# Six x buffers instead of four in the attention stage of an adaLN + MoE block, with three x loads issued together

## The chip, the cores and the metric

The kernel runs on one core of a Trainium2 chip. The metric is the device time of one execution in microseconds (us). Before the change it was 1169.64 us, the median of three runs (1169.14 to 1172.21). The profile is of one more execution.

The core has five engines with an instruction queue each: TensorE (PE; PEld is its weight load), VectorE (DVE), ScalarE (ACT), GpSimd (POOL) and SyncE (SP). Sixteen DMA engines move data for all of them; here SP and POOL issue every transfer. An engine takes its instructions in order and waits where a semaphore has not reached its count.

## The reference, cut to what matters

`x` is 16 batches of 512 tokens with 256 features, fp32.

```python
mod = (silu(c) @ wmod).reshape(16, 6, 1, 256)          # sa, ca, ga, sb, cb, gb
ga, gb = sign * max(|.|, 0.25)
h = layernorm(x) * (1 + ca) + sa
q, k, v = split(h @ Wqkv + bqkv); q, k = q/|q|, k/|k|
attn = (q * sum_tokens(k * v)) @ Wout + bout
x = x + ga * attn
h = layernorm(x) * (1 + cb) + sb
# MoE: 8192 tokens, 8 experts, top-2, capacity 1024 tokens for each (expert, choice)
for choice in (0, 1):
    rows of h for each expert -> gelu(rows @ w1[e]) @ w2[e], times the softmax weight
x = x + gb * (moe + bias)
```

## The kernel before, in words

There are two stages. The first, `attend_and_route`, goes through the 16 batches. One batch is 128 partitions x 4 rows x 256 features (512 KB). It does the first layer norm, the attention, the second layer norm and the routing, and stores x after attention to the output. POOL then scatters the normalized rows with an indirect DMA to `expert_in`, a DRAM tensor of 16 segments (8 experts x 2 choices) of 1024 rows. The second stage, `experts`, reads `expert_in` in 32 blocks of 512 rows and runs the two expert matmuls on them. Every product is built of three passes over fp32r high and low parts.

Rows of `expert_in` that no token fills must be zero and bear a token number out of range. So the whole tensor is filled first: 16 stores of 1040 KB (`store_zeros(z)`, line 293). SP issues four of them (z = 0 to 3) early, seven (4 to 10) after the modulation rows are in DRAM, and five (11 to 15) behind batch 0. The scatter of batch 0 (line 381, POOL) waits for stores 0 to 7 and that of batch 1 for 8 to 15.

The first stage is a software pipeline written out by hand: for each step n from -3 to 17 each engine goes through a fixed list of parts, each for batch n + offset. What matters here:

- SP, `load_x(m)` (line 277): the load of x for batch m into one of the buffers of `xt` (tile `xt`), semaphore `x_in`. It waits for `x1_ready` of the batch that used this buffer last.
- SP, `store_x1(m)` (line 287): the store of x after attention, semaphore `x1_out`. `load_gates(m)` (line 282): the broadcast gates of batch m.
- SP, `ahead(n)`: `store_x1(n)`, the load of x four batches later, `load_gates(n + 2)`, and for n = 0 the fill's last five stores.
- DVE, `norm1_stats` (line 819): statistics of x(m), in step m - 3. It waits for `x_in`. In the same step follow `kv_tile(0)` (line 875) of batch m - 2, the low half of h (line 866), the other kv tiles, and `attended` (line 921), the x after attention, of batch m - 3. `gated_weights` (line 902) of batch m - 2 ends the step's part that PE needs for its next output product.
- DVE, `attended(m)` also waits for the store of x1(m - 1), because `x1` has one buffer, and for `xg_in`, the add of the gated bias to xt(m).
- POOL, in step n: `bias_added(n - 1)` (line 393; it waits for the store of x1(n - 1)), `x_gated(n + 1)` (line 400, an accumulating DMA onto `xt`), row labels, and `scatter(n - 1)`, eight indirect DMAs.
- PE, `kv_tiles` (lines 629 to 634): the k and v product in two PSUM banks; a bank is free once DVE's kv tile has read it.

Step 2, for example, holds the statistics of batch 5, the kv tiles of batch 3 and `attended(2)`.

Of the kernel before, what the change touches and what calls it, by code (L numbers as in the profile page):

```python
# [9 lines left out]
U32 = mybir.dt.uint32  # L10
# [4 lines left out]
P = 128  # L15
B, T, D = 16, 512, 256
J = T // P
C = D // P
E, K = 8, 2
# [6 lines left out]
RW = D + 4  # L26
# [10 lines left out]
def adaln_moe_kernel(nc, x, Wqkv, bqkv, Wout, bout, router_w, w1, w2, ffn_bias, cond, wmod, out):  # L37
# [8 lines left out]
    with ExitStack() as whole, ExitStack() as first, ExitStack() as second:  # L46
# [9 lines left out]
        def sem(name):  # L56
# [6 lines left out]

        sb, ps = memory(first)
        front, done = attend_and_route(nc, sb, ps, sem, x_rows, Wqkv, bqkv, Wout, bout, router_w, ffn_bias, cond,
                                       wmod, gates_dram, out_rows, expert_in, ident, w1, w2, w1_raw, w2_raw)
        first.close()
# [49 lines left out]

def attend_and_route(nc, sb, ps, sem, x_rows, Wqkv, bqkv, Wout, bout, router_w, ffn_bias, cond, wmod,
                     gates_dram, out_rows, expert_in, ident, w1, w2, w1_raw, w2_raw):
    ZROWS, XDEEP, GDEEP = 8, 4, 4  # L120

    cond_sb = sb("cond_sb", [B, D])
    silu_c = sb("silu_c", [B, D])
# [47 lines left out]
    q_hi = sb("q_hi", [P, C, T], F32R)  # L171
    q_lo = sb("q_lo", [P, C, T], F32R)
    q_sq = sb("q_sq", [P, C, T])
    qln = sb("qln", [P, J])
    rq = sb("rq", [P, J])
    wo_g = sb("wo_g", [P, C, D])
    wo_hi = sb("wo_hi", [P, C, D], F32R)
    wo_lo = sb("wo_lo", [P, C, D], F32R)
    x1 = sb("x1", [P, J, D])
    h2 = sb("h2", [P, 2, J, RW])  # L180
    row = sb("row", [P, 2, J * K], U32)
    st2 = sb("st2", [P, J, 6])
    mv2 = sb("mv2", [P, J, 2])
    ln2 = sb("ln2", [P, J])
# [60 lines left out]
    def after(engine, name, count):  # L245


        if not isinstance(count, int):
            engine.wait_ge(s[name], count)
        elif count > 0:  # L250
            engine.wait_ge(s[name], min(count, B))
# [17 lines left out]
    def sync(sp):  # L269
        sp.dma_start(cond_sb[:, :], cond).then_inc(cond_in, 16)  # L270

        def gate_rows_of(m):
            return gates_dram[m * GATES:(m + 1) * GATES, :].unsqueeze(0)

        def load_x(m):
            after(sp, "x1_ready", m - XDEEP + 1)
            sp.dma_start(xt[:, m % XDEEP], x_rows[m]).then_inc(x_in[m % XDEEP], 16)

        def load_gates(m):
            after(sp, "h2_ready", m - GDEEP + 1)  # L280
            after(sp, "wog_ready", m - GDEEP + 1)
            sp.dma_start(gates[:, m % GDEEP], gate_rows_of(m)[:, CB:GA + 1]
                         .broadcast_to([P, 3, D])).then_inc(gates_in[m % GDEEP], 16)

        def store_x1(m):
            after(sp, "x1_ready", m + 1)
            sp.dma_start(out_rows[m], x1[:, :, :]).then_inc(x1_out, 16)

        zero_rows = expert_in.rearrange("(s z q r) d -> z s q r d", s=K * E, z=ZSTORES, r=ZROWS)

        def store_zeros(z):
            to = zero_rows[z]
            sp.dma_start(to, zeros[:, :, :]).then_inc(zeros_out[z // (ZSTORES // 2)], 16)

        wmod_rows = wmod.rearrange("(c p) n -> p c n", p=P)
        sp.dma_start(wmod_sb[:, :, 0:2 * D], wmod_rows[:, :, 0:2 * D]).then_inc(wmod_in, 16)
        load_x(0)
        sp.dma_start(wqkv_sb[:, :, :], Wqkv.rearrange("(c p) n -> p c n", p=P)).then_inc(wqkv_in, 16)
        sp.dma_start(bkv_f[0:48, :], bqkv[D:3 * D].unsqueeze(0).broadcast_to([48, 2 * D])).then_inc(bqkv_in, 16)
        sp.dma_start(wmod_sb[:, :, 2 * D:6 * D], wmod_rows[:, :, 2 * D:6 * D]).then_inc(wrest_in, 16)  # L300
        sp.dma_start(bias_rows[:, 0, :], ffn_bias[0, 0:1, :].broadcast_to([B, D])).then_inc(bias_in, 16)
        sp.dma_start(bias_rows[:, 1, :], bout.unsqueeze(0).broadcast_to([B, D])).then_inc(bias_in, 16)
        load_x(1)
        with nc.allow_non_contiguous_dma(reason="256 values, once"):
            sp.dma_start(bq_in[:, :], bqkv[0:D].rearrange("(c p) -> p c", p=P)).then_inc(small_in, 16)
        sp.dma_start(wout_sb[:, :, :], Wout.rearrange("(c p) n -> p c n", p=P)).then_inc(small_in, 16)
        sp.dma_start(router_sb[:, :, :], router_w.rearrange("(c p) n -> p c n", p=P)).then_inc(small_in, 16)
        load_x(2)
        sp.wait_ge(s["zeros_ready"], 2)
        for z in range(0, 4):  # L310
            store_zeros(z)

        sp.wait_ge(s["gates_ready"], 1)
        by_batch = gates_dram.rearrange("(b g) d -> b g d", g=GATES)
        sp.dma_start(by_batch[:, 0:4], gate_rows[:, 0:4]).then_inc(gates_out, 16)
        for g, at in WIDE.items():
            sp.dma_start(by_batch[:, at:at + J], gate_rows[:, g].unsqueeze(1).broadcast_to([B, J, D])
                         ).then_inc(gates_out, 16)
        sp.wait_ge(gates_out, 48)
        for m in (0, 1):  # L320
            load_gates(m)
        load_x(3)
        for z in range(4, 11):
            store_zeros(z)

        def ahead(n):
            if n < B:
                store_x1(n)
            if n + 4 < B:
                load_x(n + 4)  # L330
            if n + 2 < B:
                load_gates(n + 2)
            if n == 0:
                for z in range(11, ZSTORES):
                    store_zeros(z)

        for n in range(B - 4):
            ahead(n)

        sp.dma_start(w1_raw[:, :, :], w1[0].rearrange("(c p) f -> p c f", p=P)).then_inc(first_w_in, 16)  # L340
        sp.dma_start(w2_raw[:, :, :], w2[0].rearrange("(c p) d -> p c d", p=P)).then_inc(first_w_in, 16)
        for n in range(B - 4, B):
            ahead(n)

        sp.wait_ge(x1_out, 16 * B)
# [733 lines left out]

    ends = Ends(first_w_in, s["rank_done"], s["shares_ready"], s["h2_ready"], x1_out, biased_out, scattered)  # L1080
    return Engines(sync, gpsimd, scalar, tensor, vector), ends


# [315 lines left out]
```

## Time and profile before

| | |
|---|---|
| runs | 1169.14, 1169.64, 1172.21 us |
| profiled execution | 1170.49 us, of it span 1168.7 us |
| PE busy | 1101.6 us (94%) |
| DVE, ACT, POOL busy | 614.9, 558.0, 623.4 us |
| chain that ended last | PE 86%, DVE 8%, DMA 2% |
| bytes moved by DMA | 161.53 MB |

Busy time is the time in which an engine has an instruction in work. The chain that ended last is followed back from the last instruction: each step names the work that released the next one. The page cuts the span into 40 slices of 29.2 us. Its first three, in tenths of busy time, are 6, 8, 9 for PE and 8, 9, 9 for the DMA engines, with 310, 330 and 307 GB/s. The 28 slices from about 350 us on are mostly those of the second stage.

### The profile page before, as it was taken

What the parts mean: (1) busy time and instruction counts of PE and PEld (TensorE: products, weight loads), DVE (VectorE), ACT (ScalarE), POOL (GpSimd) and SP (SyncE); (2) the same over time, 40 slices, a digit from 0 to 9 for tenths busy, and PEclk for the clock granted to TensorE, in tenths of its full rate; (3) what the DMA queues carried; (4) which work ended last, traced back from release to release, by engine and by line L of the source; (5) the groups of instructions that cost most, each with busy time, mean ns of one, the idle gap of its engine ahead of it and who ended that gap; (6) DMA issues with size and microseconds to landing.
All of it is one profiled execution on the core that took longest, in us unless ns stands there. A gap on an engine that the chain in (4) does not pass through costs nothing.

```text
span 1168.7 us, 19266 instructions
## 1 busy us (share of the span) xinstructions
PE 1101.6 (94%) x7158; PEld 982.5 (84%) x7158; DVE 614.9 (53%) x1519; ACT 558.0 (48%) x901; POOL 623.4 (53%) x661
## 2 busy tenths in 40 slices
PE   6897999999996299999999999999999999999995
PEld 4786888888886289999999999999999999999995
DVE  7476888888876245334434434434434543444332
ACT  4575767676753264345334434434444434443430
POOL 1023545354555732747557557575574664755744
PEclk9998999999996599999999999999999999999998
DMA  8995675766855623324323422432432432322311
GB/s 310 330 307 150 156 202 151 180 178 154 256 138 134 213 69 125 101 85 133 120 78 107 154 86 90 166 105 72 152 117 77 142 110 89 104 79 78 102 56 69
DMA packets 55581, 161.53 MB, mean 138 GB/s; under 512 B 11317, under 2 KB 19976, under 8 KB 53440
## 3 DMA queue, kind: packets, MB, share of 16 engines
q0 software_dynamic: 29184, 83.40, 26.1%
q1 hardware_dynamic: 26304, 76.91, 18.8%
q8 instruction: 57, 0.93, 0.3%
q14 instruction: 36, 0.29, 0.1%
HBM read 101.61 MB, written 67.83 MB: 145 GB/s over the span
## 4 chain that ended last, share of the span: by engine, by line
PE 86%; DVE 8%; DMA 2%; issue 2%; ACT 1%; POOL 0%; SPq 0%; DVEq 0%; POOLq 0%
PE ps_y L1290 10%; PE ps_y L1292 10%; PE ps_y L1291 10%; PE ps_h L1276 10%; PE ps_h L1278 10%; PE ps_h L1277 10%; PE ps_s L672 3%; PE ps_x L1262 2%; PE ps_s L704 2%; DVE x L921 2%; PE ps_kv L629 2%; DMA xt<-in_L_attn_x 2%; PE ps_kv L630 2%; PE ps_qo L685 2%; PE ps_kv L631 1%
## 5 line engine op out<-in xcount | busy, mean ns | idle before, releaser
L1332 DVE TENSOR_TENSOR g_lo<-g,g_hi 128x1024 fp32r<-128x1024 f32 x128 | 156.9, 1226 | 412.4 <-ACT g_hi L1237 412.4
L1233 ACT ACTIVATE g<-ps_h 128x1024 f32<-128x1024 f32 x128 | 131.5, 1027 | 415.0 <-PE ps_h L1278 415.0
L1290 PE MATMUL ps_y<-w_hi,g_hi 128*128 128x256 f32 x1024 | 291.6, 285 | 0.7 <-issue 0.7
L1292 PE MATMUL ps_y<-w_hi,g_lo 128*128 128x256 f32 x1024 | 288.5, 282 | 0.0
L1291 PE MATMUL ps_y<-w_lo,g_hi 128*128 128x256 f32 x1024 | 287.9, 281 | 0.0
L1187 POOL DMA_INDIRECT out_dram<-y,ids x128 | 136.6, 1067 | 208.7 <-DVE y L1350 174.8
L381 POOL DMA_INDIRECT expert_in<-h,row x128 | 135.5, 1059 | 170.0 <-DVE h L961 94.1
L1276 PE MATMUL ps_h<-xT_hi,w_hi 128*128 128x512 f32 x512 | 203.3, 397 | 2.5 <-DVE xT_lo L1314 2.5
L1278 PE MATMUL ps_h<-xT_hi,w_lo 128*128 128x512 f32 x512 | 202.9, 396 | 0.0
L1277 PE MATMUL ps_h<-xT_lo,w_hi 128*128 128x512 f32 x512 | 202.4, 395 | 0.0
L1290 PEld LDWEIGHTS ps_y<-w_hi,g_hi 128*128 128x128 f32 x1024 | 192.9, 188 | 4.9 <-issue 0.8
L1291 PEld LDWEIGHTS ps_y<-w_lo,g_hi 128*128 128x128 f32 x1024 | 193.1, 189 | 4.3
L1292 PEld LDWEIGHTS ps_y<-w_hi,g_lo 128*128 128x128 f32 x1024 | 192.6, 188 | 0.0
L1180 POOL DMA_INDIRECT so_far<-out_dram,ids x128 | 146.4, 1144 | 63.3 <-issue 36.7
L1172 POOL DMA_INDIRECT gb<-gates_dram,ids x128 | 154.6, 1208 | 38.5 <-issue 33.8
L1237 ACT ACTIVATE g_hi<-g 128x1024 fp32r<-128x1024 f32 x128 | 135.7, 1060 | 4.1
L1278 PEld LDWEIGHTS ps_h<-xT_hi,w_lo 128*128 128x128 f32 x512 | 96.9, 189 | 22.8
L1276 PEld LDWEIGHTS ps_h<-xT_hi,w_hi 128*128 128x128 f32 x512 | 96.9, 189 | 19.9 <-issue 2.8
L1277 PEld LDWEIGHTS ps_h<-xT_lo,w_hi 128*128 128x128 f32 x512 | 97.3, 190 | 17.2
L1343 DVE SCALAR_TENSOR_TENSOR y<-ps_y,share,gb 128x256 f32<-128x256 f32 x128 | 61.3, 479 | 16.0 <-PE ps_y L1292 16.0
L629 PE MATMUL ps_kv<-wqkv_hi,hT_hi 128*128 128x512 f32 x128 | 56.0, 437 | 13.7 <-DVE kv L875 13.5
L1262 PE MATMUL ps_x<-ident,xin 128*128 128x128 f32 x256 | 34.0, 277 | 20.8 <-DMA xin<-expert_in 20.8
(174 smaller groups left out, 1684.7 us busy)
## 6 DMA issues: line engine op xcount, KB each, us to landing
expert_in<-zeros SPq DMA_DIRECT2D x16, 1040.0 KB, 15.6
xin<-expert_in SPq DMA_DIRECT2D x32, 520.0 KB, 3.7
w_raw<-in_L_ffn_w SPq DMA_DIRECT2D x16, 1024.0 KB, 6.3
xt<-in_L_attn_x SPq DMA_DIRECT2D x16, 512.0 KB, 6.2
xt<-gates_dram POOLq DMA_DIRECT2D x16, 512.0 KB, 9.6
out_dram<-x SPq DMA_DIRECT2D x16, 512.0 KB, 5.2
out_dram<-gates_dram POOLq DMA_DIRECT2D x16, 512.0 KB, 7.5
gates<-gates_dram SPq DMA_DIRECT2D x16, 384.0 KB, 6.5
```

The lines of the kernel that those rows point to most:

```text
L381: pool.indirect_dma_start(out=expert_in, out_offset=bass.IndirectOffsetOnAxis(ap=at, axis=0), in_=h2[:, par, j], in_offset=None, bounds_ch ...
L1172: pool.indirect_dma_start(out=gb[:, m % 2, j], out_offset=None, in_=gates_dram, in_offset=index(m, j, SEL)).then_inc(gb_in[m % 2], 16)
L1180: pool.indirect_dma_start(out=so_far[:, m % 2, j], out_offset=None, in_=out_flat, in_offset=index(m, j, TOK), bounds_check=B * T - 1, oob_ ...
L1187: pool.indirect_dma_start(out=out_flat, out_offset=index(m, j, TOK), in_=y[:, m % 2, j], in_offset=None, bounds_check=B * T - 1, oob_is_er ...
L1237: act.activation(g_hi[:, m % 2, 2 * q:2 * q + 2], g[:, q % 2], ACT.Copy).then_inc(ghi_ready, 1)
L1276: pe.matmul(to, w1_hi[:, w, c, fs], xT_hi[:, par, c], start=(c == 0), stop=False)
L1277: pe.matmul(to, w1_hi[:, w, c, fs], xT_lo[:, par, c], start=False, stop=False)
L1278: last = pe.matmul(to, w1_lo[:, w, c, fs], xT_hi[:, par, c], start=False, stop=(c == C - 1))
L1290: pe.matmul(to, g_hi[:, par, f, rows], w2_hi[:, w, f], start=(f == 0), stop=False)
L1291: pe.matmul(to, g_hi[:, par, f, rows], w2_lo[:, w, f], start=False, stop=False)
L1292: last = pe.matmul(to, g_lo[:, par, f, rows], w2_hi[:, w, f], start=False, stop=(f == FC - 1))
L1332: dve.tensor_tensor(g_lo[:, m % 2, 2 * q:2 * q + 2], g[:, q % 2], g_hi[:, m % 2, 2 * q:2 * q + 2].bitcast(F32), ALU.subtract).then_inc(glo ...
```

## The change

`xt` and its two groups of semaphores get six buffers (`XDEEP` 4 -> 6). The loads of x for batches 3, 4 and 5 are issued together, ahead of the fill's stores 4 to 10. In `ahead(n)` the load is that of batch n + 6. The tiles `h2` and `row` are placed further forward in the on-chip memory; nothing else of them changes.

```diff
-    ZROWS, XDEEP, GDEEP = 8, 4, 4
+    ZROWS, XDEEP, GDEEP = 8, 6, 4
...
     q_sq = sb("q_sq", [P, C, T])
+    h2 = sb("h2", [P, 2, J, RW])
+    row = sb("row", [P, 2, J * K], U32)
...
     x1 = sb("x1", [P, J, D])
-    h2 = sb("h2", [P, 2, J, RW])
-    row = sb("row", [P, 2, J * K], U32)
...
         for m in (0, 1):
             load_gates(m)
-        load_x(3)
+        for m in range(3, XDEEP):
+            load_x(m)
         for z in range(4, 11):
             store_zeros(z)
...
         def ahead(n):
             if n < B:
                 store_x1(n)
-            if n + 4 < B:
-                load_x(n + 4)
+            if n + XDEEP < B:
+                load_x(n + XDEEP)
```

SP's queue from the modulation rows to batch 2, in the kernel before (`L277` is an x load, `L293` a store of the fill, `L287` the store of x1, `L282` the gates, `x7` seven of the same in a row):

```order
L317 DMA gates_dram<-gate_rows 16x4x256 x2
L282 DMA gates<-gates_dram 128x768 x2
L277 DMA xt<-in_L_attn_x 128x1024
L293 DMA expert_in<-zeros 16x8x2080 x7
L287 DMA out_dram<-x 128x1024
L277 DMA xt<-in_L_attn_x 128x1024
L282 DMA gates<-gates_dram 128x768
L293 DMA expert_in<-zeros 16x8x2080 x5
L287 DMA out_dram<-x 128x1024
L277 DMA xt<-in_L_attn_x 128x1024
L282 DMA gates<-gates_dram 128x768
```

The same place after the change:

```order
L317 DMA gates_dram<-gate_rows 16x4x256 x2
L282 DMA gates<-gates_dram 128x768 x2
L277 DMA xt<-in_L_attn_x 128x1024 x3
L293 DMA expert_in<-zeros 16x8x2080 x7
L287 DMA out_dram<-x 128x1024
L277 DMA xt<-in_L_attn_x 128x1024
L282 DMA gates<-gates_dram 128x768
L293 DMA expert_in<-zeros 16x8x2080 x5
L287 DMA out_dram<-x 128x1024
L277 DMA xt<-in_L_attn_x 128x1024
L282 DMA gates<-gates_dram 128x768
```

The x load behind the first store of x1 was that of batch 4 and is now that of batch 6; the one behind the second was batch 5's and is now batch 7's. The loads of batches 4 and 5 stand in the row of three. At the other end of the first stage, where SP passes batches 9 to 12, the difference is (`-` before, `+` after; `L340`/`L341` are the first expert's weights, whose lines move by one):

```order
 L282 DMA gates<-gates_dram 128x768
 L287 DMA out_dram<-x 128x1024
-L277 DMA xt<-in_L_attn_x 128x1024
 L282 DMA gates<-gates_dram 128x768
 L287 DMA out_dram<-x 128x1024
-L277 DMA xt<-in_L_attn_x 128x1024
 L282 DMA gates<-gates_dram 128x768
-L340 DMA w_raw<-in_L_ffn_w 128x2x1024
-L341 DMA w_raw<-in_L_ffn_w 128x8x256
+L341 DMA w_raw<-in_L_ffn_w 128x2x1024
+L342 DMA w_raw<-in_L_ffn_w 128x8x256
```

The x loads end two batches earlier. The other engines have the same instructions in the same order.

## Rows read from the trace of the kernel before

**Rows 1.** The page, part 4: the chain that ended last, by engine.
```profile
PE 86%; DVE 8%; DMA 2%; issue 2%; ACT 1%; POOL 0%; SPq 0%; DVEq 0%; POOLq 0%
```
**Rows 2.** The chain, 84 to 110 us: start us, us, what.
```profile
78.53 13.96 DMA xt<-in_L_attn_x
...
97.66 0.43 PE ps_kv L629
...
98.59 0.23 PE ps_kv L629
```
**Rows 3.** Waits, 0 to 480 us: total us, times, longest us.
```profile
DVE st L819 <- DMA xt<-in_L_attn_x: 6.8, 2, 6.1
```
**Rows 4.** DVE in order of time: start us, us, line, operation, [idle before <- releaser].
```profile
65.75 1.40 DVE L819 BATCH_NORM_STATS2 st<-xt 128x6 f32<-128x256 f32 x4
...
76.45 1.66 DVE L921 SCALAR_TENSOR_TENSOR x<-ps_qo,rq,xt 128x256 f32<-128x256 f32 x4 [1.19 <-PE ps_qo L687]
...
92.52 1.41 DVE L819 BATCH_NORM_STATS2 st<-xt 128x6 f32<-128x256 f32 x4 [6.08 <-DMA xt<-in_L_attn_x]
...
104.63 1.66 DVE L921 SCALAR_TENSOR_TENSOR x<-ps_qo,rq,xt 128x256 f32<-128x256 f32 x4 [1.19 <-PE ps_qo L687]
...
109.93 0.88 DVE L902 SCALAR_TENSOR_TENSOR wo_g<-wout_sb,kv_cols,gates 128x256 f32<-128x256 f32 x2
...
125.14 1.66 DVE L921 SCALAR_TENSOR_TENSOR x<-ps_qo,rq,xt 128x256 f32<-128x256 f32 x4 [1.08 <-PE ps_qo L687]
```
**Rows 5.** SP's issues in order of time.
```profile
29.37 5.77 SPq L293 DMA_DIRECT2D expert_in<-zeros  x7
57.52 0.35 SPq L287 DMA_DIRECT2D out_dram<-x  x1
...
59.22 7.39 SPq L293 DMA_DIRECT2D expert_in<-zeros  x5
78.14 0.35 SPq L287 DMA_DIRECT2D out_dram<-x  x1
...
80.55 2.39 SPq L282 DMA_DIRECT2D gates<-gates_dram  x1
```
**Rows 6.** Line 293, the fill's stores issued from 63 to 66 us.
```profile
L293 SPq DMA_DIRECT2D expert_in<-zeros x2: 2391/2458/2524, 61.7 to 64.1; - x2
...
DMA to landing us min/median/max: 21.0/22.9/24.9
```
**Rows 7.** Line 277, an x load issued at 106.7, after the fill.
```profile
DMA to landing us min/median/max: 4.4/4.4/4.4
```
**Rows 8.** PE in order of time, the first matmul behind the wait.
```profile
94.30 0.79 PE L629 MATMUL ps_kv<-wqkv_hi,hT_hi 128*128 128x512 f32 x1 [6.39 <-DVE kv L875]
```
**Rows 9.** Two windows: us, five engines' busy (count), PEclk, DMA share, GB/s.
```profile
45.00:50.00 5.00, 3.71 (x16) 2.53 (x15) 5.00 (x16) 3.12 (x12) 0.00 (x0) 1.00 1.00 421
95.00:100.00 5.00, 5.00 (x29) 3.88 (x27) 3.00 (x11) 2.20 (x8) 0.00 (x0) 0.70 0.97 139
```
**Rows 10.** Line 400, x_gated(2), issued by POOL at 61.5 us.
```profile
DMA to landing us min/median/max: 21.5/21.5/21.5
```
**Rows 11.** Line 287, the store of x1(1) issued at 78.14: issue to landing.
```profile
DMA to landing us min/median/max: 12.2/12.2/12.2
```
**Rows 12.** Line 282, the gates of batch 3 issued at 80.55.
```profile
DMA to landing us min/median/max: 13.9/13.9/13.9
```
**Rows 13.** POOL in order of time, x_gated(3).
```profile
93.03 1.30 POOL L400 DMA_DIRECT2D xt<-gates_dram  x1
```
**Rows 14.** PE in order of time around batches 14 and 15.
```profile
344.34 1.93 PE L672 MATMUL ps_s<-ones_f,q_sq 128*128 128x1 f32 x16
...
349.04 1.84 PE L662 MATMUL ps_m<-rk,kv 128*128 128x1 f32 x16
...
359.18 3.55 PE L672 MATMUL ps_s<-ones_f,q_sq 128*128 128x1 f32 x16
...
367.65 0.31 PE L687 MATMUL ps_qo<-wo_hi,q_lo 128*128 128x256 f32 x1
```

## The prediction

> **What bounds the kernel now.** I read the chain that ended last first. It lies on PE for 86% of the span and on DVE for 8%; DMA has 2% of it [rows 1]. The change touches neither an instruction of PE nor one of DVE, so it can only win or lose where a transfer is in the chain, or a matmul that is slow because of one. The chain in order of time shows where: between 78 and 92 us one x load stands in it for 13.96 us, and kv matmuls follow [rows 2]. The list of waits says how often such a thing happens: DVE's statistics waited for an x load twice, 6.8 us in all, and 6.1 of them at once [rows 3]. The other is 0.7 us.
>
> DVE in order of time then shows the place. At 92.52 the statistics of batch 5 start after 6.08 us of idleness, released by the x load [rows 4]. SP had issued that load at about 78.5, right behind the store of x1(1), and both stood behind the last five stores of the fill, of which the last was issued at about 64.1 and landed 24.9 us later, at 89.0 [rows 5, 6]. The x load landed at 78.53 + 13.96 = 92.49. A load of the same size after the fill takes 4.4 us [rows 7].
>
> **What the stall costs.** The wait of 6.08 us is not the whole price. Step 1 runs from its statistics at 65.75 to `attended(1)` at 76.45, 10.70 us. Step 2 runs from 92.52 to 104.63, 12.11 us, for the same instructions [rows 4]. The 1.41 us between them are PE's. It had no free PSUM bank while DVE stood still, idled 6.39 us [rows 8], and came back with matmuls that take 0.43 us where they take 0.23 a moment later [rows 2]; the granted clock is 0.70 in that window, a mix of the two levels of 1.2 and 2.4 GHz, and 1.00 at 45 to 50 us [rows 9].
>
> The sum by periods: `attended` starts at 76.45, 104.63 and 125.14. The step with the stall takes 28.18 us and the next 20.51. Between them lie 7.67 us; by the two terms it is 6.08 + 1.41 = 7.49. I take 7.6, between the two.
>
> The Trainium skill (TensorE: Matmul & The Clock Gate, Terms) prices such a stretch as the throttled time times one half. By it the slow stretch here, 94.30 to about 98.1, would cost 1.9 and the sum would be 8.0. The trace gives 1.41, since part of the step does not wait for PE, and the measurement decides.
>
> **The change, part by part.**
>
> The loads of batches 4 and 5 now go out at about 29.4 and 29.9, right behind that of batch 3. Batch 5's data are wanted on DVE at about 92.52 - 6.08 = 86.4, over 50 us later. This wait goes, all of it. What is late next in step 2? DVE goes on to the kv tile, and PE has its banks back 6 us earlier. The step is then bound as step 1 and step 3 are, by the chain of DVE and PE, where `attended` waits 1.19 and 1.08 us for PE [rows 4]. `attended(2)` should start at 104.63 - 7.6 = 97.0.
>
> The same two loads push everything behind them on SP's ring back. They are 1.05 MB. At the 421 GB/s of the busy stretch [rows 9] that is 2.5 us; each as long as a load that runs alone, 2 x 4.4 = 8.8 us [rows 7]. A cost below zero is excluded, since no byte less stands ahead of the fill. I take 2.5, because the stretch in question is the busy one. The load of batch 6 takes the place of batch 4's and batch 7's that of batch 5's, so nothing more is added. What stands behind, with its need after the gain:
>
> - The store of x1(0): issued at 57.52, while the first part of the fill ends at about that time [rows 5]. POOL waits for it and then issues `x_gated(2)` at 61.5, which lands at 83.0 [rows 10]. With 2.5 it lands at 85.5, with 8.8 at 91.8; wanted at 97.0. Hidden.
> - SP's own issue of the last five stores ends at 66.6 [rows 5]; with 8.8 at 75.4. It is wanted again at 78.1. Hidden.
> - The store of x1(1): lands at 78.14 + 12.2 = 90.3 [rows 5, 11]. `attended(2)` needs it. With 2.5 it lands at 92.8, with 8.8 at 99.1, against 97.0. Hidden by 4.2 us in my case; at the far bound it costs 2.1.
> - POOL waits for the same store ahead of `x_gated(3)`, which it issued at 93.0 [rows 13]. By the slowest such transfer, 21.5 us [rows 10], it lands at 115 in my case, wanted by `attended(3)` at 125.14 - 7.6 = 117.5 [rows 4]. Hidden.
> - The gates of batch 3: land at 80.55 + 13.9 = 94.5 [rows 5, 12]. `gated_weights(3)` needs them at 109.93 - 7.6 = 102.3 [rows 4]. With 2.5 they land at 97.0, with 8.8 at 103.3, which is behind the store's 2.1 and adds nothing to it.
> - The last stores of the fill: 89.0 + 2.5 = 91.5. The scatter of batch 1 wants them when its rows are ready, which is behind `attended(2)`. At the far bound they land at 97.8, still ahead of `attended(2)` at 99.1. Hidden.
>
> So this part costs nothing, with 2.1 us as its far end. If its cover went, each further us of delay of that store would cost one us.
>
> Later steps: the x loads are two batches further ahead, where DVE never waited for them [rows 3]. No gain and no loss. The end of the x loads two batches earlier gives SP two issues less beside work that waits for DVE. Nothing.
>
> The places of `h2`, `row` and what lies behind them in memory: the trace shows no price of an address. Steps 2 and 3 use other buffers of `xt` than step 1, and apart from the wait their rows have the same durations to within 0.01 us [rows 4]; I take nothing, and keep 1 us either way.
>
> All 7.6 us lie ahead of the second stage, which hangs on the first by semaphores alone, so it moves forward as a whole. One thing may not move along: at the end of the first stage PE's clock falls. From the start of the length sums, the same work to the end of the output product takes 349.04 - 344.34 = 4.70 us at the high level and 367.96 - 359.18 = 8.78 at the low one [rows 14]. A fall one batch earlier or none there is worth up to 4.1 us either way. I take zero, since the same work precedes the fall, only sooner.
>
> Sum against the profiled execution: 1170.49 - 7.6 = 1162.9 us. That execution lies 0.85 above the median of the runs shown, so for the median it is 1169.64 - 7.6 = 1162.0.
>
> **The rivals.**
>
> 1. The next transfer behind the fill takes the wait over in part. For it: the store of x1(1) lands at 90.3, just 2.2 us ahead of the load that is removed. Against it: it is wanted at 97.0, 10 us after that load was. A delay by 6.7 us is needed before it costs anything. With delays of 9 to 13 us the gain is 5.3 to 1.3 and the time for the median 1164.3 to 1168.3. The Trainium skill (DMA: Bandwidth & Descriptors, Queues, rings and completion order) says that an engine's ring is consumed in order. By it this store, whose place behind the fill is unchanged, is late by the whole length of what is put ahead of it. That is the 2.5 us above and leaves the gain whole.
> 2. The clock at the end of the first stage falls elsewhere. For it: the fall is there [rows 14], and PE's pattern ahead of it is one batch among 14 alike ones. Time 1162.0 + 4.1 = 1166.1, or 1157.9.
> 3. The change does not do what it says: x(5) is early, but DVE waits for something else that came at about the same time, hidden now by the x load. What could hide there is a k copy for line 875 or a transfer of POOL. Against it: the idleness has one end, and after it only 1.41 us are lost, which the matmuls explain. Gain 0 to 3, time 1166.6 to 1169.6.
> 4. Slower than before: the two loads in front of the fill delay it so far that the store of x1(1) lands beyond 104.63 us. That takes 14.3 us of delay, over the 8.8 of the far bound. It would need the loads to run beside POOL's accumulating transfers at much less than either rate, so that the fill's end moves to 103. With 20 us of delay: 1169.64 + 5.7 = 1175.3. Nothing in the rows comes near that.
>
> **How the numbers follow.** The forecast (the whole wait gone, delays hidden) gets 0.80, with 1162.0 and, by the address and small changes of the clock, 1160 to 1164.5 as its own range. Rival 1 gets 0.06, rival 2 0.07 (half on either side), rival 3 0.04, rival 4 0.03. A measurement of this kernel can tell about 0.3%, 3.5 us, from no change; the bound is at 1166.1. Faster: the forecast, half of rival 1 and most of rival 2, 0.88, which I lower to 0.86 for what I have not seen. Same: 0.10. Slower: 0.04. The range goes from 1158.5, near the lower end of rival 2, to 1166.5, its upper end and the middle of rival 1.
>
> **What would show it.** Right: no wait of DVE for an x load near 86 us; statistics of batch 5 at 86.4; `attended(2)` at 97.0 with a wait of about 1.2 us for PE; kv matmuls of 0.23 us there; the store of x1(1) landed by 93 and the gates of batch 3 by 97; every later step 20.5 us; the second stage unchanged in length. Wrong: `attended(2)` released by the store of x1; a new wait of POOL that reaches `attended(3)`; a step of the first stage longer than 20.6 us; or another length of the stretch from 340 us to the first expert matmul.

## The result and the profile after

The changed kernel takes 1167.07 us, the median of 12 runs (1163.92 to 1170.97), beside 1170.91 us for the kernel before in its 12 runs (1169.0 to 1174.47). The ratio is 0.9968, interval 0.9952 to 0.9983: 3.7 us faster, with 2.0 to 5.6 us as its interval. Forecast were 7.6 us and a range of 1158.5 to 1166.5.

The profiled execution alone would have looked better: 1164.34 us with a span of 1162.6, against 1170.49 and 1168.7. DVE in order of time, changed kernel, around the place of the old wait (start us, us, line, operation, [idle before <- releaser]; lines behind the edits moved by one):

```profile
56.26 1.66 DVE L922 SCALAR_TENSOR_TENSOR x<-ps_qo,rq,xt 128x256 f32<-128x256 f32 x4 [4.30 <-PE ps_qo L688]
...
76.91 1.66 DVE L922 SCALAR_TENSOR_TENSOR x<-ps_qo,rq,xt 128x256 f32<-128x256 f32 x4 [1.23 <-PE ps_qo L688]
...
86.81 1.40 DVE L820 BATCH_NORM_STATS2 st<-xt 128x6 f32<-128x256 f32 x4
...
97.56 1.66 DVE L922 SCALAR_TENSOR_TENSOR x<-ps_qo,rq,xt 128x256 f32<-128x256 f32 x4 [1.22 <-PE ps_qo L688]
...
118.21 1.66 DVE L922 SCALAR_TENSOR_TENSOR x<-ps_qo,rq,xt 128x256 f32<-128x256 f32 x4 [1.22 <-PE ps_qo L688]
```

The reader is to see that the statistics of batch 5, at 86.81, have no idleness before them, where [rows 4] had 6.08 us, and that step 2 takes 97.56 - 76.91 = 20.65 us instead of 28.18. The list of waits has the first load of the program left and nothing else:

```profile
DVE st L820 <- DMA xt<-in_L_attn_x: 0.8, 1, 0.8
```

The difference of the two profiled spans, 6.1 us, can be laid out by the starts of `attended`. Batch 0 comes 0.43 us later (56.26 against 55.83). Step 2 is 7.53 shorter. From `attended(2)` to `attended(15)` it is 264.20 us instead of 263.43, 0.77 more. From there to the end 800.8 instead of 800.6. Together with 0.03 in step 1: 0.43 + 0.03 - 7.53 + 0.77 + 0.2 = -6.1.

What was expected to become late behind the fill did so by about what was worked out. The store of x1(1), issued at 78.59, took 13.9 us (12.2 in [rows 11]) and landed at 92.5. The gates of batch 3, issued at 81.22, took 15.3 (13.9 in [rows 12]) and landed at 96.5. `x_gated(2)`, issued at 63.07, took 20.4 (21.5 in [rows 10]) and landed at 83.5. All lie ahead of the times at which they were wanted, as `attended(2)` shows: PE released it, after 1.22 us.

So the wait is gone and nothing took its place. Still the runs show half of the gain. Their times are spread, and their mean granted clock with them: five of the 12 lie at 1163.9 to 1164.7 us with a clock of 0.972 or 0.973 (the profiled one is of these), four at 1170.6 to 1171.0 with 0.966 or 0.967. The median stands in a gap: six runs took 1165.52 us or less, six 1168.62 or more.

### The profile page after: what moved, and what is told of

The parts are those of the page before. It is cut to its first block, busy times and chain, and to the rows that moved or that the text cites. A ratio compares the mean times of both kernels' runs of the same rounds, so it can differ in the third digit from the quotient of the medians.

```text
span 1162.6 us, 19266 instructions
## 1 busy us (share of the span) xinstructions
PE 1101.0 (95%) x7158; PEld 982.3 (84%) x7158; DVE 614.9 (53%) x1519; ACT 557.7 (48%) x901; POOL 623.6 (54%) x661
## 3 DMA queue, kind: packets, MB, share of 16 engines
q1 hardware_dynamic: 26304, 76.91, 19.1%
## 4 chain that ended last, share of the span: by engine, by line
PE 87%; DVE 8%; issue 2%; DMA 1%; ACT 1%; POOL 0%; SPq 0%; DVEq 0%; POOLq 0%
PE ps_y L1291 11%; PE ps_y L1293 10%; PE ps_y L1292 10%; PE ps_h L1277 10%; PE ps_h L1279 10%; PE ps_h L1278 10%; PE ps_s L673 3%; PE ps_s L705 2%; PE ps_x L1263 2%; DVE x L922 2%; PE ps_kv L630 2%; PE ps_qo L686 2%; PE ps_T L697 2%; PE ps_kv L632 1%; PE ps_kv L631 1%
## 5 line engine op out<-in xcount | busy, mean ns | idle before, releaser
L1181 POOL DMA_INDIRECT so_far<-out_dram,ids x128 | 146.7, 1146 | 63.1 <-issue 36.7
```

Of the source, the lines that this page charges most:

```text
L1181: pool.indirect_dma_start(out=so_far[:, m % 2, j], out_offset=None, in_=out_flat, in_offset=index(m, j, TOK), bounds_check=B * T - 1, oob_ ...
```

## The experiments

The theory at the start was that the saving in step 2 is fixed and that TensorE's clock makes up the rest (A). Against it stood the new addresses (B) and the cost of the two loads ahead of the fill (C). A2 says that the wait takes up what the first steps lose, so that only the kernel before is protected from a late start; A3 adds the addresses; the other letters are rivals, each told in the expectation where it first stands. The kernels of the first four runs shared a chip, and so did the next four and the last four. Each ratio is to runs of the kernel before on the same chip. A difference between two such ratios has an interval of about 3 us either way.

### The layout alone

```diff
-    xt = sb("xt", [P, XDEEP, J, D])
+    xt = sb("xt", [P, XDEEP + 2, J, D])      # XDEEP stays 4
...
+    h2 = sb("h2", [P, 2, J, RW])             # placed as in the changed kernel
+    row = sb("row", [P, 2, J * K], U32)
```

> The kernel before with the memory layout of the changed one (six x buffers allocated, four used, h2 and row placed as there); the order of the loads is the old one. Theory A (the change saves the x wait in step 2, a fixed 7 us, and what differs beyond it from execution to execution is TensorE's granted clock): as before, wait of 6.1 us for the x load of batch 5, attended(2) near 104.6, ratio 1.000 within 0.3%. Rival B (the new addresses cost time and eat half of the gain): attended(15) 3 us later than before and a ratio of 1.003.

1.0009 (0.9993 to 1.0025). No case for B at 1.003, but the rows show a smaller price. Busy time of PE's weight loads in the window from 130 to 250 us, by shape (count | busy us, mean ns | idle), in the kernel before, then with the layout alone:

```profile
L687 PEld LDWEIGHTS ps_qo<-wo_hi,q_lo 128*128 128x128 f32 x48 | 9.0, 188 | 0.0
```
```profile
L687 PEld LDWEIGHTS ps_qo<-wo_hi,q_lo 128*128 128x128 f32 x48 | 9.2, 192 | 0.0
```

The two other passes of the output product have the same 188 and 192 ns, while those of the q product stay at 188 or 189. A step takes 20.66 us instead of 20.61, and so it is in every profile here with the new layout and without the bytes of the next experiment, in the steps in which the clock holds. The second finding is the wait itself, in the list of waits and on DVE in order of time:

```profile
DVE st L819 <- DMA xt<-in_L_attn_x: 2.8, 2, 2.1
```
```profile
93.01 1.40 DVE L819 BATCH_NORM_STATS2 st<-xt 128x6 f32<-128x256 f32 x4 [2.10 <-DMA xt<-in_L_attn_x]
105.02 1.66 DVE L921 SCALAR_TENSOR_TENSOR x<-ps_qo,rq,xt 128x256 f32<-128x256 f32 x4 [1.24 <-PE ps_qo L687]
```

With the old order of loads the wait was here 2.1 us long and not 6.1. `attended(1)` had come at 79.33, 2.9 us later than in [rows 4], and the x load landed at 93.0. Step 2 took 25.69 us, 5.0 over a step without a wait. The layout is not what shortened the wait: it was 3.65 us in a profile with the old layout, shown below. And 1.6 of the 5.0 us are not the wait's. From 82 to 87 us, ahead of it, the granted clock was 0.70, and the profile with five buffers, below, has such a fall in the same step, with no wait, and takes 22.24 us for it. The wait itself cost here some 25.69 - 22.24 = 3.4 us.

### The addresses, undone

```diff
+    pad = sb("pad", [P, 208])                # 832 bytes behind row, changed kernel
     qln = sb("qln", [P, J])
```

> The changed kernel with 832 unused bytes per partition behind row, so that the tiles behind it, wo_hi and wo_lo among them, are moved by a multiple of 1024 bytes against the kernel before instead of by 16576. Theory (the 0.04 to 0.05 us by which each step is longer are those addresses: the weight loads of the output product 192 instead of 188 ns): 188 ns again and 20.61 us from step to step. Rival (the deeper x buffers or the loads cost it): 192 ns or 188 ns, and 20.65 us.

```profile
L689 PEld LDWEIGHTS ps_qo<-wo_hi,q_lo 128*128 128x128 f32 x48 | 9.0, 187 | 0.0
```

The weight loads are back at 187 to 188 ns and the steps in which the clock holds at 20.60 to 20.63 us. So the 0.04 to 0.05 us a step are the addresses of what stands behind `row`, not the deeper buffers. Over 15 steps that is 0.6 to 0.8 us. Which of the tiles it is, and what in an address matters, was not tried. (The one run took 1170.06 us; it had a late batch 0, see below.)

### Five buffers

```diff
-    ZROWS, XDEEP, GDEEP = 8, 6, 4
+    ZROWS, XDEEP, GDEEP = 8, 5, 4
```

> The changed kernel with five buffers: the loads of batches 3 and 4 go ahead of the fill's second part, that of batch 5 behind the store of x1(0), still ahead of the fill's third part; 512 KB less stands ahead of that third part. Theory A: no wait for x(5), attended(2) near 97.5 as with six, ratio 0.993 to 0.997 according to how many executions have the longer stretch at the low clock. Rival C (the two loads ahead of the fill cost time somewhere in the first stage): a ratio lower by 0.2 to 0.3% than with six buffers.

0.9956 (0.9933 to 0.9979). The interval holds the changed kernel's 0.9968, and also C's 0.994 to 0.995, so the ratio alone decides nothing. The rows leave C little. In the changed kernel's profile no wait behind the fill grew, and of the 0.43 us by which batch 0 comes later, 0.27 are there before the moved loads are issued: SP's first store of the gate rows (line 315) is at 23.98 us instead of 23.71. The profiled execution was one of the long ones, with a span of 1170.7 us, and it shows what such an execution is made of. DVE at batch 0, then windows (us, busy of PE, PEld, DVE, ACT, POOL, granted clock, DMA share, GB/s), two of them around a short fall of the clock and two of the setup:

```profile
60.62 1.66 DVE L922 SCALAR_TENSOR_TENSOR x<-ps_qo,rq,xt 128x256 f32<-128x256 f32 x4 [4.29 <-PE ps_qo L688]
```
```profile
82.50:87.50 5.00, 4.86 (x21) 4.11 (x21) 4.72 (x17) 1.41 (x3) 0.57 (x1) 0.66 1.00 321
290.00:295.00 5.00, 4.86 (x24) 4.29 (x25) 4.71 (x17) 1.41 (x3) 0.00 (x0) 0.68 1.00 229
30.00:40.00 10.00, 8.29 (x46) 7.56 (x44) 3.51 (x11) 5.42 (x16) 0.67 (x1) 0.67 1.02 222
40.00:50.00 10.00, 10.00 (x37) 7.85 (x36) 2.25 (x6) 4.19 (x8) 0.00 (x0) 0.70 1.02 420
```

The same two windows of the setup in the changed kernel's profile:

```profile
30.00:40.00 10.00, 8.29 (x51) 7.40 (x50) 3.97 (x12) 4.41 (x11) 0.00 (x0) 0.84 0.98 247
40.00:50.00 10.00, 8.72 (x40) 6.51 (x40) 5.59 (x16) 6.86 (x18) 0.00 (x0) 0.98 1.02 426
```

`attended(0)` comes at 60.62 instead of 56.26, 4.4 us later, with a granted clock of 0.66 instead of 0.86 over the stretch from 25 to 50 us, so that it was longer at its low level of 1.2 GHz. Two single steps, each with a fall to that level, take 22.24 and 22.29 us instead of 20.65, 1.6 us each. 4.4 + 2 x 1.6 = 7.6, of the span's 8.1 us over that of the changed kernel. The wait for x is absent here too.

### TensorE kept busy between the stages

```diff
         front_over(pe)
+        for _ in range(100):
+            pe.transpose(ps_h[:, 0, 0, 0:P], ident[:, :], ident[:, :])
         turn_x(0)
```

> The kernel before, with 100 extra 128x128 transposes of the identity into a free PSUM bank between the two stages, where TensorE waits for the last scatters; their results are not used. They take some 14 us of the 16 between the end of the first stage and the first block. Theory A: the first expert matmuls run at the high clock from the start (0.23 instead of 0.43 us), which saves about 3 us, and if it was the return of the clock that differs from execution to execution, the runs lie within 2 us of each other. Rival D (the differences come from elsewhere, in the first stage or in DMA): the same spread of 5 us as before, only 3 us lower.

> The changed kernel with the same 100 transposes between the stages, results not used. Theory A: 7 us faster than the kernel before with the transposes (ratio to the kernel before 0.991), runs within 2 us of each other. Rival D: again two groups of runs, 6 us apart.

0.9985 (0.9971 to 0.9999) and 0.9934 (0.9912 to 0.9955). The 3 us at the first expert matmuls did not come: from `attended(15)` to the end the second kernel takes 800.2 us, the changed one without the transposes 800.8. PE in order of time in the second of these kernels:

```profile
377.22 13.66 PE L1298 MATMUL ps_h<-ident 128*128 128x128 f32 x100 [4.69 <-DVE h L962]
393.29 1.09 PE L1263 MATMUL ps_x<-ident,xin 128*128 128x128 f32 x8 [2.42 <-DMA xin<-expert_in]
396.85 0.77 PE L1277 MATMUL ps_h<-xT_hi,w_hi 128*128 128x512 f32 x1 [2.46 <-DVE xT_lo L1317]
397.42 0.63 PE L1278 MATMUL ps_h<-xT_lo,w_hi 128*128 128x512 f32 x1
397.84 0.63 PE L1279 MATMUL ps_h<-xT_hi,w_lo 128*128 128x512 f32 x1
```

The transposes brought the clock up, but after idle gaps of 2.42 and 2.46 us the expert matmuls run at the low level again, with starts 0.42 us apart. The six runs of the changed kernel with them lay within 2.6 us, as theory A had it, but the 12 of the kernel before still spread over 5.2 (1166.95 to 1172.13), and of 36 runs of the changed kernel, the one with five buffers and the delayed one below, 11 took 1170.6 us or more (1174.5 for the delayed one): six runs without a long one can be chance. The kernel before speaks against the clock's return between the stages as the cause of the spread; the granted clock in the setup, below, shows where most of it comes from. The pair differs by 0.51%, 6.0 us.

Up to the end of the first stage the first of these kernels is the kernel before, instruction for instruction. In its profile the wait was shorter all the same, and step 2 took 25.34 us instead of 28.18:

```profile
91.99 1.40 DVE L819 BATCH_NORM_STATS2 st<-xt 128x6 f32<-128x256 f32 x4 [3.65 <-DMA xt<-in_L_attn_x]
```

### A delay as a dose

```diff
         def output(m, i, par):
+            if m == 0:
...
+                for _ in range(32):
+                    pe.transpose(ps_T[:, 0, 0:P], ident[:, :], ident[:, :])
```

> The kernel before with 32 extra 128x128 transposes ahead of the output product of batch 0 (results not used): TensorE, and with it attended(0), is 4 us later. Theory A2 (the wait for x(5) ends at a time set by the fill, near 92.5 us, so in the kernel before it takes up what the first steps lose): the wait in step 2 shrinks from 6 to 2 or 3 us, attended(2) stays within 1 us of 104.6, ratio 1.000 to 1.001. Rival E (the wait has a fixed length of 6 us, as it hangs on SP's issue at x1(1)): attended(2) at 108.6, ratio 1.0035.

> The changed kernel with the same 32 transposes. Theory A2: nothing there takes the 4 us up, attended(2) 4 us later than in the changed kernel, near 101.6 where the clock holds, and the ratio to the kernel before 1.000 instead of 0.9968, so that it differs from the kernel before with the delay by 0.1% or less. Rival E: 0.6% faster than the kernel before with the delay, as the whole wait of 6 us and its clock are saved.

1.0026 (1.0014 to 1.0038) and 0.9992 (0.9973 to 1.0011). The kernel before became 3.0 us slower, and the changed one 2.8 (0.9992 against 0.9968). Theory A2 said that the kernel before would take the delay up in its wait. It did not:

```profile
79.91 1.66 DVE L926 SCALAR_TENSOR_TENSOR x<-ps_qo,rq,xt 128x256 f32<-128x256 f32 x4 [1.09 <-PE ps_qo L692]
...
96.35 1.41 DVE L824 BATCH_NORM_STATS2 st<-xt 128x6 f32<-128x256 f32 x4 [6.45 <-DMA xt<-in_L_attn_x]
108.38 1.66 DVE L926 SCALAR_TENSOR_TENSOR x<-ps_qo,rq,xt 128x256 f32<-128x256 f32 x4 [1.19 <-PE ps_qo L692]
```

The wait is 6.45 us, and `attended(2)` comes at 108.4. That is as rival E has it, which ties the wait to what SP issues behind the steps: the fill's last five stores stand behind the store of x1(0), issued here at 61.09 instead of 57.52, and the x load landed 3.8 us later. For the pair neither letter is right. It differs by 0.34%, 4.0 us, where A2 said 0.1% or less and E 0.6%.

### TensorE kept busy in the setup

```diff
             for j in range(J):
+                if m == 0 and j == 2:
+                    for _ in range(28):
+                        pe.transpose(ps_T[:, 0, 0:P], ident[:, :], ident[:, :])
...
                 mod_columns(4, 3).then_inc(s["rmod_ready"], 1)
+                pe.wait_ge(s["gates_ready"], 1)
+                for _ in range(12):
+                    pe.transpose(ps_s[:, 384:512], ident[:, :], ident[:, :])
```

> The kernel before with 28 transposes (results not used) in TensorE's gap of 3.7 us between the second and third kv tile of batch 0, and 12 in its gap of 1.8 us ahead of the first kv sums. Theory A2 (the first steps lose 0 to 5 us by a low clock that begins at these gaps; the kernel before takes that up in its wait): attended(0) at 54 to 56 in nearly all executions, the wait in step 2 at 6 us or more, ratio 1.000 within 0.15%. Rival F (the clock falls whether the gaps are filled or not): attended(0) between 56 and 61 as before.

> The changed kernel with the same 28 and 12 transposes. Theory A2: attended(0) at 54 to 56 and attended(2) at 95 to 97.5, the executions near 1171 go away, median 1163 to 1165, ratio 0.993. Rival F: ratio 0.9968 and two groups of runs as in the changed kernel.

0.9984 (0.9969 to 1.0) and 0.9939 (0.9921 to 0.9958). In the changed kernel with them the clock does not fall in the setup and `attended(0)` comes 2.5 us earlier than in the changed kernel's profile:

```profile
30.00:40.00 10.00, 9.64 (x72) 8.77 (x71) 3.97 (x12) 5.29 (x13) 0.91 (x1) 1.00 1.03 270
```
```profile
53.73 1.66 DVE L928 SCALAR_TENSOR_TENSOR x<-ps_qo,rq,xt 128x256 f32<-128x256 f32 x4 [4.29 <-PE ps_qo L694]
```

The six runs took 1161.64 to 1165.83 us, median 1164.14, none near 1171. Six runs alone would prove little, as above, but rival F falls by the profiles: in all five with these 40 transposes the granted clock from 25 to 50 us is 1.00 and `attended(0)` comes at 52.7 to 53.7, where the seven without them or a delay have 55.8 to 60.8.

In the kernel before the ratio 0.9984 is at the edge of the 0.15% expected, and its interval reaches 1.0, though batch 0 came 3.1 us earlier than in the profile before. A2 expected 6 us or more of waiting in step 2, and there were 3.57. The rest stood one step earlier, in a second wait, for the x load of batch 4, which was issued right behind the store of x1(0) and found the fill's seven stores still in the queue:

```profile
65.62 1.41 DVE L825 BATCH_NORM_STATS2 st<-xt 128x6 f32<-128x256 f32 x4 [2.90 <-DMA xt<-in_L_attn_x]
```

Step 1 took 24.82 us and step 2 26.33, together 9.9 over two plain steps. What the early start gave, the waits took. The pair differs by 0.45%, 5.3 us.

### All gaps, and the fastest version

The kernels of the last experiment, with more transposes: into `ps_kv` in the last steps (16 ahead of each of the last two rank products, 14 ahead of the last turn of x1, 8 ahead of the last logits, 35 at the end), 114 between the stages, and 18 behind `turn_x(0)`.

```diff
         def ranks(m, i, par):
+            if m >= B - 2:
+                filler(16)                   # 16 transposes of ident into ps_kv
...
         front_over(pe)
+        for _ in range(114):
+            pe.transpose(ps_h[:, 0, 0, 0:P], ident[:, :], ident[:, :])
         turn_x(0)
+        for _ in range(18):
+            pe.transpose(ps_h[:, 0, 0, 0:P], ident[:, :], ident[:, :])
```

> The kernel before with transposes of the identity (results not used) in TensorE's gaps: 28 and 12 in the setup, 16, 14, 8, 16 and 35 in the last steps of the first stage, 114 and 18 between the stages up to the first expert matmul. Theory A3 (gain of the change = the surplus of step 2, 4.7 to 7.9 us as the transfers behind the fill fall, less 1 us for the new addresses; the rest of the spread is the granted clock in the first stage): clock near 0.99, 350 us to the first expert matmul shorter by 4 to 8 us, ratio 0.992 to 0.996. Rival G (the low clock there is off the path that sets the end, since the last scatters on POOL set it): ratio 0.998 as with the setup's transposes alone.

> The changed kernel with the same transposes. Theory A3: 5 to 6 us faster than the kernel before with them (0.43 to 0.5% lower ratio), runs within 4 us of each other. Rival H (the change itself gives 3.75 us, whatever the clock does): 0.32% lower. Full 7.6 us as predicted would be 0.65%.

> The changed kernel with the transposes in TensorE's gaps and the 832 unused bytes. Theory A3: as with the transposes alone, 0.5 to 1 us lower, the fastest of all; ratio 0.988 to 0.991. If the addresses play no part: the same as without the bytes.

0.992 (0.9901 to 0.9939), 0.9864 (0.9845 to 0.9883) and 0.9873 (0.9856 to 0.9891). The changed kernel with the transposes is 15.9 us faster than the kernel before, and beats both; with the 832 bytes it cannot be told from without. Its profile, PE at the last steps and at the experts' start, then DVE at the last batch:

```profile
347.72 1.94 PE L722 MATMUL ps_kv<-ident 128*128 128x128 f32 x16
350.03 0.26 PE L731 MATMUL ps_m<-onehot,ones_b 128*128 128x16 bf16 x4 [0.37 <-DVE onehot L1027]
...
389.57 3.91 PE L1318 MATMUL ps_h<-ident 128*128 128x128 f32 x18
393.24 0.48 PE L1294 MATMUL ps_h<-xT_hi,w_hi 128*128 128x512 f32 x1
393.56 0.39 PE L1295 MATMUL ps_h<-xT_lo,w_hi 128*128 128x512 f32 x1
```
```profile
356.86 1.66 DVE L939 SCALAR_TENSOR_TENSOR x<-ps_qo,rq,xt 128x256 f32<-128x256 f32 x4 [1.91 <-PE ps_qo L694]
```

`attended(15)` comes at 356.86 instead of 361.76: 2.6 us of it at batch 0 and 2.4 in the last step, which takes 16.29 us instead of 18.71. From there to the end it is 799.1 instead of 800.8; the expert matmuls are at the high level from the first one on (0.39 us by the row, as deep in the stage), though the 18 transposes took 3.91 us at a lower one and held the start back.

Rival G (the low clock off the path) expected 0.998 for the kernel before with the transposes and falls by its 0.992. The pair differs by 0.56%, 6.6 us. Rival H (3.75 us whatever the clock does) is less likely by that than theory A3's 5 to 6, but with six and five runs it lies near the edge of what they allow. In the kernel before with the transposes the wait for x was the longest of all:

```profile
92.98 1.40 DVE L836 BATCH_NORM_STATS2 st<-xt 128x6 f32<-128x256 f32 x4 [8.99 <-DMA xt<-in_L_attn_x]
```

## Why the prediction was wrong

**Where it was right.** The statistics' wait for x(5) went whole. The store of x1(1), the gates of batch 3 and `x_gated(2)` landed within 2 us of the times given for them, and none was waited for. `attended(2)` came at 97.56 (97.0 forecast), in its profile at the high clock, and the second stage kept its length. Rivals 1, 3 and 4 did not come about: nothing took the wait's place, and a gain stands in five pairs of kernels. For the profiled execution the sum gave 1162.9 us, and it took 1164.34.

**How the miss divides.** The time is 5.1 us over the forecast of 1162.0. Of these 1.3 are the base: the sum started from 1169.64, the median of three runs, and 12 runs of the same kernel have 1170.91. The other 3.8 are the gain, 3.8 us between the medians instead of 7.6. The range was missed by 0.6 us, less than the base is off, so that it was missed at all is partly the luck of the draw. That the gain came out at half is not.

**The step that failed first: the price of the wait was taken from one execution.** The working took 28.18 - 20.51 = 7.67 us and called it the saving. (The plain step is 20.61 us, not the 20.51 of the one after the wait, which makes 7.6.) What a step 2 with the old loads costs over one without a wait (20.61, or 20.65 with the new layout) is in the six profiles that have it:

| kernel with the old order of loads | attended(1) | x(5) landed | wait | step 2 over a plain step |
|---|---|---|---|---|
| before | 76.45 | 92.5 | 6.08 | 7.6 |
| layout alone | 79.33 | 93.0 | 2.10 | 5.0 |
| 100 transposes between the stages | 78.35 | 91.9 | 3.65 | 4.7 |
| delay | 79.91 | 96.3 | 6.45 | 7.9 |
| transposes in the setup | 77.55 | 91.1 | 3.57 | 5.7 |
| transposes in all gaps | 74.00 | 93.0 | 8.99 | 11.0 |

It goes from 4.7 to 11.0. The first three rows are those with nothing put into the first steps. Their mean is 5.8, or 5.2 where the 1.6 us of the clock's fall are taken from the second, and the profile that the prediction had to go by is the longest of them. The two rows with transposes in the setup have an early start, and the fifth has 4.2 us more in step 1. In five of the six x(5) landed between 91.1 and 93.0 though `attended(1)` moved over 5.3 us, so what the first steps lose is partly taken back in this wait, and only in the kernel before. But the dose of 4 us contradicts it as a rule: there the load landed at 96.3. From the store of x1(0) to that landing it took 35.0 us in the profile before and 35.2 with the delay, against 32.6 and 32.5 in the layout's and the 100 transposes' kernels, which ran on one chip. In the two with transposes in the setup it took 36.7 and 37.9: there the DMA engines were still at full work with the fill when the store of x1(0) was issued (busy shares of 0.99 and 1.02 from 54 to 56 us), where in the profile before they had nearly run dry (0.27 from 56 to 58 us). So an early start does not bring the load early, which is shown; that a late one is also taken back rests on two profiles, against the one with the delay. What makes the transfers behind the fill 2.5 us faster there was not found out. It stays open.

**The second: the addresses, taken at nothing.** They cost 0.04 to 0.05 us a step, 0.6 to 0.8 us in all, shown with the layout alone and undone by 832 bytes. The prediction had named a step over 20.6 us as a sign of being wrong, and the steps took 20.65. The prediction argued from the durations of three rows on DVE that no address has a price. The price was on PE, in weight loads of 192 instead of 188 ns, which none of those rows are. The 1 us kept for it in the range was enough.

**The third: the clock, looked for at the wrong place.** Rival 2 put a moving fall of the clock at the end of the first stage, with 4.1 us. There step 15 took 18.7 to 18.9 us in nine of the eleven profiles without transposes in those steps, and 17.8 and 19.5 in the other two. What differs most from execution to execution is the setup. `attended(0)` follows the granted clock from 25 to 50 us in the seven profiles without transposes or a delay ahead of it: 55.8 to 56.6 us where that clock was 0.86 (three profiles), 57.7 at 0.80, 58.7 at 0.73, 60.6 and 60.8 at 0.66. Besides these there are single steps, which take 1.6 us more where the clock falls in them; four of the seven have one or two of these. The four runs of the changed kernel near 1171 us have the same mean clock (0.966 and 0.967) as the profiled executions that show a late batch 0 and one or two such steps. That they are made of the same is argued from this, as none of the four was itself profiled. Both profiled executions had little of it: the kernel before has a mean granted clock of 0.9687 over 69 runs on three chips and 0.970 in its profile, the changed one 0.970 over its 12 runs and 0.972 in its profile. The range ended at 1166.5 and left out half of the runs.

**Putting it together.** 5.2 to 5.8 us by the first three rows of the table, less 0.7 for the addresses, gives 4.5 to 5 us. The pairs of kernels that differ only by the change gave, by their ratios, 3.7 (alone), 4.0 (both delayed), 5.3 (both with transposes in the setup), 6.0 (between the stages) and 6.6 us (in all gaps). By the medians of the runs it is 3.8, 5.3, 6.1, 6.1 and 6.6. All are beneath the 7.6 forecast. The bare pair is the lowest, but its interval reaches to 5.6; whether the last 1 us is more than chance is not settled. That the executions without a profile had waits as short as these is argued from three profiles, not shown. The rule of the Trainium skill that was weighed (TensorE: Matmul & The Clock Gate, Terms: half of the throttled time) would have given 8.0, further off, since not the rate but the length of the wait was what varied.

## What to carry to other kernels

A wait that a transfer ends is a sample, not a constant: before its length goes into a sum, look how far the release moves in a second execution, and take the price as a range. The same holds for the median of three runs. Work that is made faster ahead of such a wait may only lengthen it, as the setup's transposes did in the kernel before. When a tile grows, compare the mean durations of the weight loads from the tiles behind it. And where TensorE's clock falls in gaps that nobody can close, idle transposes into a free bank are a cheap cure: on the kernel before those in all gaps gave 9.4 us, more than the better prefetch gave in any pair.

## What the runs showed of the hardware that was not expected

- A weight load of 128x128 fp32r takes 192 ns instead of 188, and the matmul pass with it 283 instead of 279, after its tiles moved by 16576 bytes; moved by another 832 it takes 187 to 188 again.
- With the clock at its high level after 13.7 us of transposes, idle gaps of 2.42 and 2.46 us followed, with eight transposes between them, and the next matmuls ran at 1.2 GHz.
- With the same setup instructions on TensorE, batch 0 came between 55.8 and 60.8 us as the granted clock from 25 to 50 us went from 0.86 down to 0.66; single steps at varying places took 1.6 us more where the clock fell.
